# First layer: the causal masks of the key-major scores move from TensorE to GpSimd

## The edit

The four mask products of each head leave `km_scores`, and with them the tile `maskk` and its load. The exponentials are now taken of unmasked scores. GpSimd gets a new function, `drop_future`: for each head it waits for the exponential and writes zeros over the future part of the four diagonal blocks with two `affine_select` instructions in place, one over three blocks (3 x 128 columns, a stride of 512 apart) and one over the fourth (128 columns). `pv` waits for the new semaphore `a_zero` in place of `a_exp`. The query-major masks stay. GpSimd's other work keeps its order, with the zeros of heads 0 to 7 ahead of `third_max_part(b, 1)` and those of heads 8 to 15 behind it. Two semaphores (`c_gate`, `f_tmp`) are merged into others so that one is free for `a_zero`.

```diff
-        maskk = sb("maskk", [P, P], BF16)
...
-        probs = ar(o, 8 * KM).rearrange("p (h n) -> p h n", h=8); o += 8 * KM
+        probs = ar(o, 8 * KM).rearrange("p (h n) -> p h n", h=8)
+        diag3 = [ar(o + KM * h, 3 * S) for h in range(8)]; o += 8 * KM
...
+            def drop_future(b, h0, h1):
+
+                for h in range(h0, h1):
+                    pool.wait_ge(s["a_exp"], H0 * b + h + 1)
+                    pool.sem_inc(s["settled"], 1)
+                    three = diag3[h % 8].rearrange("p (k n) -> p k n", n=S)[:, :, 0:P]
+                    gp.affine_select(three, three, [[0, 3], [1, P]], ALU.is_ge, 0.0, base=0, channel_multiplier=-1)
+                    one = probs[:, h % 8, KM_OFF[3]:KM_OFF[3] + P]
+                    gp.affine_select(one, one, [[1, P]], ALU.is_ge, 0.0, base=0, channel_multiplier=-1)\
+                        .then_inc(s["a_zero"], 1)
...
             with pool.Fori(0, B - 1) as b:
+                drop_future(b, 0, HG)
                 third_max_part(b, 1)
                 ln_pool(2 * b + 1)
+                drop_future(b, HG, H0)
                 third_parts(b + 1, 2 * b + 2)
                 residual_bias(b + 1, NT * (2 * b + 2))
                 third_max_part(b + 1, 0)
+            drop_future(B - 1, 0, HG)
             third_max_part(B - 1, 1)
+            drop_future(B - 1, HG, H0)
...
-                    pe.wait_ge(s["a_exp"], H0 * b + 4 * n + 4)
+                    pe.wait_ge(s["a_zero"], H0 * b + 4 * n + 4)
...
-                        mm(sc[:, at:at + KM_W[kt]], kst[0:STACK, h, kt * P:(kt + 1) * P], qst[0:STACK, h, kt * P:S],
-                           start=True, stop=False)
-                        last = mm(sc[:, at:at + P], identb[:, :], maskk[:, :], start=False, stop=True)
+                        last = mm(sc[:, at:at + KM_W[kt]], kst[0:STACK, h, kt * P:(kt + 1) * P],
+                                  qst[0:STACK, h, kt * P:S], start=True, stop=True)
```

More of the change, by code:

```diff
@@ L280, in program @@
         guard_v size_ready gabo_done pre_pool preset ln_stats ln_mv ln_var ln_rstd xhat_ready a_xT a_h a_qk a_p1
-        a_r1 a_p2 a_p3 a_stack0 a_stack1 a_v a_vc a_s1 a_max a_mT a_m1 a_m2 a_m3 a_m4 a_mrow0 a_mrow1 a_s2 a_exp
+        a_r1 a_p2 a_p3 a_stack0 a_stack1 a_v a_vc a_s1 a_max a_mT a_m1 a_m2 a_m3 a_m4 a_mrow0 a_mrow1 a_s2 a_exp a_zero
         a_pv a_oT a_oTT a_rc a_ctx a_cT a_cTe a_o a_tmp a_x a_xb b_xT b_h b_g b_u b_sg b_gt b_o b_tmp b_x c_xT
-        h_high c_h h_low c_gr c_gx c_gp c_g1 c_gate c_p c_sq c_ss c_rk0 c_rk c_qn c_qT c_qe c_v c_ve c_vm
+        h_high c_h h_low c_gr c_gx c_gp c_g1 c_p c_sq c_ss c_rk0 c_rk c_qn c_qT c_qe c_v c_ve c_vm
         c_s c_mx c_e c_ri c_pT c_pTe c_o c_on c_oT c_oe c_w c_tmp c_x d_h0 d_h d_kept d_yT d_yh d_lr d_lx d_l d_lc d_xT d_hT
         d_g d_u d_sg d_gt d_o d_tmp d_x r_v r_read r_R r_exp r_xr r_scatter r_pos_ok m_in0 m_in1 m_xT m_xTe m_gu
-        m_sg m_a m_aT m_aTe m_d m_y m_out0 m_out1 m_gather0 m_gather1 m_gather2 m_gather3 f_tmp f_x f_out""".split()
+        m_sg m_a m_aT m_aTe m_d m_y m_out0 m_out1 m_gather0 m_gather1 m_gather2 m_gather3 f_x f_out""".split()
         identb_d, maskq_d, maskk_d, maskw_d, before_d, kaug_d = (
@@ L310, in _ @@
             sp.dma_start(kst[BIAS_ROW:STACK], kaug_d).then_inc(s["in_const"], 16)
-            for dst, src in ((identb[:, :], identb_d), (maskq[:, :], maskq_d), (maskk[:, :], maskk_d),
+            for dst, src in ((identb[:, :], identb_d), (maskq[:, :], maskq_d),
                              (maskw[:, :], maskw_d), (before[:, :], before_d)):
@@ L1003, in c_in @@
                 dve.wait_ge(s["c_g1"], b + 1)
-                v.reciprocal(g1[:, :], small[:, 0:32]).then_inc(s["c_gate"], 1)
+                v.reciprocal(g1[:, :], small[:, 0:32]).then_inc(s["settled"], 1)
                 for t in range(NT):
@@ L1226, in _ @@
                 dve.wait_ge(s[f"m_gather{group}"], 16 * (GATHERS[group + 1] - GATHERS[group]))
-                x_update(b, t, yg[:, t, :], G1 + 1 + 2 * b, s["f_tmp"], s["f_x"], t % 2, t)
+                x_update(b, t, yg[:, t, :], G1 + 1 + 2 * b, s["d_tmp"], s["f_x"], t % 2, TILES + t)
         @block.tensor
@@ L1464, in _ @@
                     mod_columns(1, range(4))
-                    pe.wait_ge(s["in_const"], 16 * 6)
+                    pe.wait_ge(s["in_const"], 16 * 5)
                     pe.wait_ge(s["preset"], 3)
```

## What the kernel has to compute

```python
scores = jnp.einsum('bhqd,bhkd->bhqk', q, k)
causal = j <= i
scores = jnp.where(causal[None, None], scores, NEG)
scores = scores + bias[None]                      # ALiBi
scores = scores / jnp.sqrt(jnp.float32(D))
w = jax.nn.softmax(scores, axis=-1)
ctx = jnp.einsum('bhqk,bhkd->bqhd', w, v).reshape(b, s, e)
...
x = x + ga * _L0_attn_ref(h, L0_attn_Wq, L0_attn_Wk, L0_attn_Wv, L0_attn_Wo, L0_attn_bo)
```

## Baseline

| what | value |
|---|---|
| median of three runs | 1156.82 us |
| the profiled execution, its own time | 1156.18 us |
| its span in the profile | 1154.5 us |
| mean granted clock of TensorE | 0.952 of full |
| TensorE matmul busy | 1013.9 us (88%) |
| VectorE busy | 577.8 us (50%) |
| ScalarE busy | 379.7 us (33%) |
| GpSimd busy | 190.2 us (16%) |
| share of the chain that ended last | TensorE 73%, VectorE 15%, ScalarE 5% |

### Its profile

The page is one execution under the profiler, slowest core; times in us unless marked ns, Lnnn a source line. Parts: engine busy times, 40 slices in busy tenths (PEclk is TensorE's granted clock), DMA queues, the critical chain, the costliest instruction groups (busy, mean ns, idle before and its releaser), DMA issues.

```text
span 1154.5 us, 16748 instructions
## 1 busy us (share of the span) xinstructions
PE 1013.9 (88%) x5843; PEld 705.7 (61%) x5844; DVE 577.8 (50%) x1436; ACT 379.7 (33%) x683; POOL 190.2 (16%) x169
## 2 busy tenths in 40 slices
PE   4878899889988987789999988989989999999990
PEld 3744566456645664576787776867778555666660
DVE  4476554565546652354564573664655452322234
ACT  2235422531253134233542543453454121111110
POOL 4022200020002000002402400410330014000015
PEclk9979989989998999798999989989999999999995
DMA  5951620081009000320000000000030742111104
GB/s 180 152 197 35 80 31 2 1 91 19 1 1 104 5 1 2 146 82 1 1 2 1 19 0 0 0 18 0 0 128 1 284 153 73 37 45 45 45 32 150
DMA packets 44804, 62.45 MB, mean 54 GB/s; under 512 B 7159, under 2 KB 37751, under 8 KB 44375
## 3 DMA queue, kind: packets, MB, share of 16 engines
q1 hardware_dynamic: 42126, 54.73, 20.5%
q0 software_dynamic: 2640, 7.21, 1.9%
HBM read 37.33 MB, written 11.81 MB: 43 GB/s over the span
## 4 chain that ended last, share of the span: by engine, by line
PE 73%; DVE 15%; ACT 5%; issue 4%; POOL 1%; DMA 1%; DVEq 0%; POOLq 0%; ACTq 0%; SPq 0%
PE ps L1265 14%; PE ps L1548 8%; PE ps L1278 7%; PE ps L1722 7%; PE ps L1636 5%; PE ps L1739 3%; PE ps L1336 3%; DVE arena L887 3%; PE ps L1355 3%; PE ps L1536 2%; PE ps L1602 2%; DVE xhat L786 2%; PE ps L1238 2%; PE ps L1379 2%; PE ps L1306 2%
## 5 line engine op out<-in xcount | busy, mean ns | idle before, releaser
L887 DVE TENSOR_REDUCE arena<-ps 128x1 f32<-128x512 f32 (+3 forms) x256 | 119.7, 488 | 51.2 <-PE ps L1338 45.2
L1548 PE MATMUL ps<-arena_parts,gates_bc_parts 128*128 128x512 f32 x384 | 109.9, 408 | 4.2 <-DVE arena L1017 3.8
L583 ACT ACTIVATE arena<-ps 128x1280 f32<-128x1280 f32 x64 | 77.5, 1236 | 96.5 <-PE ps L1381 96.5
L1336 PE MATMUL ps<-arena 99*128 99x512 bf16 (+3 forms) x256 | 80.7, 324 | 16.9 <-DVE arena L887 13.6
L1265 PE MATMUL ps<-arena_parts,gates_bc_parts 128*128 128x512 f32 x256 | 90.4, 444 | 0.8 <-ACT arena_parts L540 0.7
L490 POOL TENSOR_TENSOR rnorm<-ssq,minus_half 128x8 f32<-128x8 f32 x32 | 52.7, 1647 | 229.5 <-DVE ssq L1011 229.5
L791 DVE SCALAR_TENSOR_TENSOR utmp<-ps,gates_bc 128x256 f32<-128x256 f32 x64 | 26.9, 421 | 118.3 <-PE ps L1636 57.1
L1548 PEld LDWEIGHTS ps<-arena_parts,gates_bc_parts 128*128 128x128 f32 x384 | 69.5, 189 | 24.6 <-DVE arena L1017 9.3
L1722 PE MATMUL ps<-arena,gates_bc 128*128 x184 | 82.9, 593 | 0.6 <-ACT gates_bc L740 0.6
L1379 PE MATMUL ps<-arena 102*128 102x512 bf16 (+3 forms) x256 | 65.8, 304 | 5.2 <-ACT arena L583 2.9
L1336 PEld LDWEIGHTS ps<-arena 99*128 99x128 bf16 x256 | 25.6, 100 | 68.7 <-DVE arena L887 40.3
(11 more groups left out here) (197 smaller groups left out, 1984.5 us busy)
## 6 DMA issues: line engine op xcount, KB each, us to landing
arena<-arena SPq DMA_DIRECT2D x96, 128.0 KB, 6.7
arena<-in_gu SPq DMA_DIRECT2D x8, 1024.0 KB, 14.2
WA<-in_dn SPq DMA_DIRECT2D x8, 512.0 KB, 12.5
routed_rows<-arena SPq DMA_DIRECT2D x23, 128.0 KB, 1.9
gates_bc<-routed_rows SPq DMA_DIRECT2D x23, 128.0 KB, 2.0
routed_out<-gates_bc POOLq DMA_DIRECT2D x23, 128.0 KB, 2.0
x_all<-in_x SPq DMA_DIRECT2D x4, 512.0 KB, 13.3
arena<-in_wkv SPq DMA_DIRECT2D x1, 2048.0 KB
```

Source lines behind the costliest of these rows:

```text
L583: ac.activation(probs[:, h % 8, :], banks(3 * (h % 2), 3)[:, 0:KM], ACT.Exp, scale=float(D0) ** -0.5).then_inc(s["a_exp"], 1)
L887: v.reduce_max(rowmax[:, h:h + 1, qt], ps[:, banks_of[u % len(banks_of)], 0:(qt + 1) * P], AX_X)\
L1336: mm(ps[:, bank, 0:(qt + 1) * P], qst[0:MAX_ROW, h, qt * P:(qt + 1) * P], kst[0:MAX_ROW, h, 0:(qt + 1) * P], start=True, stop=False)
L1548: last = mm(ps[:, bank + half, :], h[:, c, t * P:(t + 1) * P], w[:, c, col + half * 512:col + half * 512 + 512], start=(i == 0), stop=(i = ...
```

## A guess before measuring

TensorE and VectorE alternating were taken to bound the maxima stretch, exponentials the second half. About 5 us saved against 4 us added gave minus 1 us: 1156 us predicted, 1149 to 1168 for 8 in 10.

## On the chip

The edit hardly moved the run time (+0.35%).

The changed kernel took 1161.61 us in the median of 17 runs (1154.04 to 1164.38), the kernel before 1156.17 us (1153.44 to 1160.56); the ratio is 1.0035, 95% interval 1.0018 to 1.0051. It is slower by a third of a per cent.

What follows compares the result with a forecast made beforehand.

Steps and rivals of the forecast that it cites:

- 256 mask products leave: TensorE sheds 15 us in all; about 1.25 us a batch lie on the path, 5 us in all.
- the zeros and their hand-over: GpSimd's zeros between each batch's last exponential and last product with the values: 1.05 us a batch, 4 us in all.
- the second hand-over: Extra hand-over between the last exponential and the last product with the values, estimated at 0.15 us a batch.
- The sum is a wash, minus 1 us: Whole kernel: about 5 us saved by the masks' leaving against 4 us added by the zeros, net minus 1 us.
- The two terms: On the path: mask products leaving, 5 us saved; GpSimd's zeros with their hand-over, 4 us added.
- the forecast of no change: Whole kernel at 1156 us; a time within 0.3% of before was given 0.39.
- The way forecast for a slower kernel: GpSimd's zeros at 1.7 us a head fall behind the exponentials: about 1172 us; slower by over 0.3% given 0.32.
- The late start: Batch 0: GpSimd, still busy with weights, starts its zeros late and holds up the maxima; part of the 1172 us case.

## Afterwards

### Why the prediction was right on the path and wrong on the time

The main cause of the slowdown: most runs of the changed kernel run TensorE at a lower mean clock. The kernel before had a median granted clock of 0.952, with 67 of 80 runs at 0.950 or above; the changed one 0.944, with 6 of 29. Runs of the changed kernel at 0.955 and 0.956 took 1154.0 and 1155.6 us, those at 0.942 mostly 1163 us. A line through 192 runs of nine kernels gives 0.70 us for 0.001 of clock (0.47 to 0.83 for single kernels); by it the changed kernel is 0.6 us faster than before at the same clock, and its lower mean clock (0.9459 against 0.9521, the means of 29 and 80 runs) costs 0.0062 x 700 = 4.3 us, together the 3.8 us between the means of the two kernels' runs. The line says what goes with a lower clock; that the clock makes the time is seen in two traces of the changed kernel, where the same matmuls take up to twice as long in the stretches at half clock: 19 of them fill 4 us that held 26.

Where the clock falls: at the head of the stretch in which the maxima are taken, TensorE waits for VectorE 1.30 and 0.62 us, and is busy 2.04 of 4 us there; with the masks it waits 1.06 and 0.62 us and is busy 2.28. In a trace of the changed kernel at 0.942 it runs at 1.2 GHz from about 199 to 206 and from 315 to 322 us, behind that head in two batches, and once more at 230 us; a trace of the same kernel at 0.955 has the same waits and none of the three. They are 17 of some 30 us that the one trace has at 1.2 GHz beyond the other. These two batches took 5.0 us longer. Another 2.9 us were lost ahead of the first batch, where the kernels' traces differ among themselves too (the first exponential comes between 80.1 and 84.9 us); what that has to do with the change was not tried.

That the small load at the head has a part in it is made likely, not shown, by adding load back: 16 useless products in the idle time of the head raise it to 2.94 us busy, and 10 of 12 runs came out at 0.950 or above, with a median of 1157.1 us. The same products in idle time some 20 us later left the clock at 0.9465 (4 of 12 runs) and the time at 1159.5 us. Against it stands the kernel with the zeros and with the masks of heads 8 to 15 back: it has the small load at the head, only 2 of 11 runs at 0.950 or above, and yet in its trace at 0.945 the clock holds at every head and is low behind the last batch instead, for some 27 us between 455 and 490 us against 14 in the 0.955 trace.

TensorE's granted clock has two levels in these traces, 0.50 and 1.00, and the same kernel came out between 0.941 and 0.956. The Trainium skill's page "TensorE: Matmul & The Clock Gate", in "Part 1: The HAM clock gate", says that the default state is throttled and that activity releases the throttle, and that the number of slow matmuls of one kernel varies from run to run. The traces agree, with the two levels and the range of clocks just given.

What stays open is why this change lowers the clock. The kernel with neither masks nor zeros has the same 2.04 us busy at the head and yet kept a median clock of 0.954; made longer, to batches as far apart as the changed kernel's, it had 0.952. With both masks and zeros it was 0.9545. So neither fewer products nor the waits for GpSimd lower the clock by themselves, only both together, and the small load at the head is not enough. What else the waits for GpSimd bring was not found.

Point by point:

- That 256 mask products leave, 15 us of TensorE, of which 1.25 us a batch lie on the path, 0.8 in the stretch of the maxima and 0.46 behind it: nearly right in sum, not in its parts. Counted from the first exponential of batch 0, the exponential of head 7 came 0.30 us earlier (0.06 for each of the later heads, where 0.12 was forecast), and the last two exponentials another 0.63, together 0.93 us. One part was put too high and one too low.
- That the zeros and their hand-over cost 1.05 us a batch: right in size. TensorE stood idle 0.97 us before the last product with the values, for GpSimd, and the 0.93 us gained were all lost there: 37.45 us from the first exponential to that product, before and after. One head's zeros took 0.81 us, 0.9 was estimated. The 0.15 us for the second hand-over had no row behind it; from the end of the zeros to the product it was 0.05 us, from the exponential's end to the zeros 0.16.
- "The sum is a wash, minus 1 us": right at the same clock, minus 0.6 us by the line, and 112.58 us from one batch to the next in place of 112.62. The two terms are borne out by themselves: with the masks gone and no zeros, the kernel is 5.6 us faster than before at equal clock (5 forecast), with the zeros added and the masks kept 4.4 us slower (4 forecast). Four times 0.93 us are 3.7, so some of the 5.6 lies outside the stretch read here; where is not known.
- The step that failed is that this sum is the whole effect. It counted only what of the products and the hand-over lies on the path, and put what the change does to TensorE's clock at nothing, without a reason. The runs showed a mean clock lower by 0.0062, worth 4.3 us; the forecast of no change, 1156 us, fell 5.6 us short of 1161.6. The range, 1149 to 1168, holds the measured time by its width, that is by luck: nothing in it allowed for the clock.
- The way forecast for a slower kernel was GpSimd falling behind the exponentials with 1.7 us a head, and a late start in batch 0. It took 0.81 us a head. The late start came, 92.33 us with the first exponential done at 81.6, but GpSimd had caught up by head 7, and the exponentials kept their pace of 2.0 us a head meanwhile. The kernel got slower in a way that was not named.

### What to carry to other kernels

A change that takes work off TensorE and adds a wait can win on the path and lose it again to a lower clock, as here; neither did so alone. So compare the granted clocks of many runs, not only times, and compare times at equal clock to see what the path gained. A trace of one run with a low clock shows where the clock fell in that run; another kernel lost it elsewhere. One profile can be the uncommon run; put its own time beside the median before reading a gain from it. When a mask moves from the accumulation to another engine, count the hand-over behind the last of a group, for the ones before it hide.

### What the runs showed of the hardware

- GpSimd's `affine_select` in place on f32 took 0.52 us for 128 x 384, 1.4 ns a column, and 0.29 us for 128 x 128, 2.3 ns a column; the 128 x 512 subtraction of two f32 operands (1.18 us) takes 2.3 ns a column.
- With sixteen 128-column products that nothing reads, placed in idle time, the median granted clock was 0.9515 in one place and 0.9465 in another, without them 0.944 (not all on one chip; the kernel before had 0.952 to 0.953 on each).
- The mean granted clock goes with most of the spread of one kernel's runs: over 80 runs of the kernel before the correlation of time and clock is -0.94, from 1151.3 us at 0.959 to 1162.4 at 0.945.
